# First projection of lane 0: order of rotations, square sums, key sums, minima and the gating of lane 1

## The chip, the cores and the metric

The kernel runs on the 8 cores of one Trainium2 chip. Each core takes two of the 16 batch elements; the cores do not talk to each other. The metric is the device time of the slowest core in microseconds (us). TensorE multiplies and transposes, VectorE, ScalarE and GpSimd do the elementwise work, SyncE issues the transfers. Each engine runs its own instructions in program order, and engines wait for each other through semaphores (counters).

## What is computed

Per batch element x has 512 rows of 256. A modulated layer norm goes into a first attention G (one head of 256 columns), whose output is gated and added. A second modulated norm goes into two layers of a local attention with 8 heads of 64 and a gated feed-forward part:

```python
h = _layernorm(x) * (1 + ca) + sa
x = x + ga * _L0_attn_ref(h, ...)            # stage G
h = _layernorm(x) * (1 + cb) + sb
x = x + gb * _L0_ffn_ref(h, ...)             # two layers
# a layer:
q, k, v = split(shift_token(x) @ wqkv)
q, k = rotary_xpos(l2norm(q) * qs, l2norm(k) * ksc)
x = x + local_attention(q, k, v) @ wo        # windows of 128 keys, this and the one before
h = layernorm(shift_token(x)); a, g = split(h @ w1 + b1)
x = x + (a * gelu(g)) @ w2 + b2
```

l2norm divides each head of q and k by the root of its sum of squares. As a division by one number per row and head it can follow the rotation.

## The kernel before

**Lanes and stages.** A core works on two lanes (its batch elements) of 4 tiles of 128 rows. `first_G` does stage G of lane 0. `Q_beside_G` (passes o = 0, lane g = 1) lays the first projection of lane 0 beside stage G of lane 1; this is the place of the change. Then follow, for each pass o = 0 to 3 (two lanes by two layers), `S(o)`, the local attention, and `Q_beside_F`, the next pass's projection beside this pass's feed-forward part. All engines run these same lists of pieces; each engine has its own function for a piece, or none. The order in a list is thus the program order on every engine.

**A projection.** For each tile t, TensorE makes q, k and v in banks 0, 1, 2 (L806, 6 products each, written as 18 matmuls per tile; `q_proj_q`, `q_proj_k`, `q_proj_v`). ScalarE squares q and k (L1087) and copies v (L1100). VectorE sums the squares per head (`q_sum`, L1405) and rotates: `rotate` writes bank times cosine into `rot` (L1420) and bank halves times sine into `sine` (L1422, two instructions), first for q, then for k; `q_rot_k` ends with the q sum, `rot` plus `sine` (L1432). GpSimd takes the power -0.5 of the sums (`q_proj`, L1717 and L1719, result `rn`) and then adds the two parts of k (`q_rot_k`, L1724, the key sum). VectorE multiplies q and k by `rn` (`q_fin`, L1440, "the normalising" of a tile below). TensorE turns q and k (`q_turn`, L826 and L831), ScalarE copies them out (L1109, L1111). TensorE's next q may be written once q is rotated, the next k once k is. After tile 0 GpSimd also splits the weight wo in two parts (`wo_parts`, L1668 and L1671) before it goes on to tile 1.

**Lane 1's stage G beside it.** Values with a bias on VectorE (L1310, L1311), multiplied by a gate on GpSimd (`g_proj`, L1612, 4 instructions, "the gating"); the norm of lane 0's result on VectorE (`g_norm`, L1288, 4 instructions); scores on TensorE (L746), minima on VectorE (L1317, L1320), exponentials on ScalarE (L1052), transposes of the probabilities (L756, copied at L1058), weighting of the values (L772), output adds (`g_out`, L1333).

**Local attention.** `S(o)` on VectorE goes over 16 groups n of two heads: the masked minimum of n (L1452, two halves), one over the sums and the scaling of the exponentials of n - 2 (L1457, L1465). TensorE makes the scores of n and n + 1 together (L853); ScalarE the exponentials (L1120). TensorE turns the last tile of q and k only at n = 3, behind the first two pairs of scores. `mask_min` of groups 4 and up waits for scores that need that turned tile.

Of the kernel before, what the change touches and what calls it, by code (L numbers as in the profile page):

```python
# [24 lines left out]
ALU = mybir.AluOpType  # L25
# [16 lines left out]
def build(nc, x_spill, x_in, w_q, b_q, w_k, b_k, w_v, b_v, w_out, b_out, wqkv, q_scale, k_scale, wo, ln_g, ln_b,  # L42
# [4 lines left out]
    T = N // P  # L47
# [17 lines left out]
    with ExitStack() as ctx:  # L65
# [182 lines left out]
        def nth(o, per_pass, k):  # L248

            return o * per_pass + k  # L250
# [82 lines left out]
        def pieces(**own):  # L333
            nothing = lambda *a: None
            p = {name: own.get(name, nothing) for name in PIECES}

            p["q_proj"] = lambda o, t: (p["q_proj_q"](o, t), p["q_proj_k"](o, t), p["q_sum"](o, t), p["q_proj_v"](o, t))
            p["q_rot"] = lambda o, t: (p["q_rot_q"](o, t), p["q_rot_k"](o, t))
            if "g_pT" not in own:
                p["g_pT"] = lambda g: [p["g_pT_tile"](g, t) for t in range(T)]  # L340
            return p
# [29 lines left out]
        def Q_beside_G(p, o, g):  # L371

            p["g_stats"](0)
            p["g_query"](g)
            p["g_proj"](g)
            p["g_norm"](0)
            p["g_score"](g, 0, 1)
            p["q_load"](o)
            p["g_score"](g, 1, 3)
            p["g_sim"](g, 0, 2)  # L380
            p["q_proj"](o, 0)
            p["q_rot"](o, 0)
            p["g_score"](g, 3, T)
            p["g_sim"](g, 2, T)
            p["q_fin"](o, 0)
            p["q_proj"](o, 1)
            p["q_rot"](o, 1)
            p["g_pT"](g)
            p["q_turn"](o, 0)
            p["g_pv"](g, 0)  # L390
            p["q_fin"](o, 1)
            p["q_proj"](o, 2)
            p["q_rot"](o, 2)
            p["g_out"](g, 0)
            p["q_turn"](o, 1)
            p["q_fin"](o, 2)
            p["q_proj"](o, 3)
            p["q_rot"](o, 3)
            p["g_pv"](g, 1)
            p["g_out"](g, 1)  # L400
            p["q_turn"](o, 2)
            p["q_fin"](o, 3)

        def Q_beside_F(p, o, f):

# [816 lines left out]
        def _(dve):  # L1222
# [205 lines left out]

            def q_rot_k(o, t):
                rotate(o, t, (1,))  # L1430
                dve.wait_ge(rot_ready, nth(o, 8, 2 * t + 1))
                dve.tensor_tensor(rot[:, t % 2, 0], rot[:, t % 2, 0], (first_sine if o and t == 0 else sine)[:, 0], ALU.add).then_inc(q_ready, 1)  # L1432

# [49 lines left out]
            def S(o):  # L1483

                for n in range(NSIM + LAG_V + 1):
                    if n < NSIM:
                        mask_min(o, n)
                    if 2 <= n < NSIM + 2:
                        one_over_sums(o, n - 2)
                    if 2 <= n < NSIM + 2:  # L1490
                        normalise(o, n - 2)
                    if o < PASSES - 1 and n == NSIM + LAG_V:
                        sum_squares(o + 1, 0)
                        rotate(o + 1, 0, (0,))
                    w = {LAG_V + 5: 0, LAG_V + 9: 1, NSIM + LAG_V - 2: 2, NSIM + LAG_V: 3}.get(n)
                    if w is not None and not (o == LAST and w == T - 1):
                        oT_rest(o, w)
                    if o == LAST and n == NSIM + LAG_V - 1:
                        f_stats(o, 0, 0)
                        f_stats(o, 0, 1)  # L1500
                    w = {LAG_V + 9: 0, LAG_V + 12: 1, NSIM + LAG_V - 1: 2}.get(n)
                    if w is not None:
                        f_wo(o, w)

                    t = ({6: 0, 12: 1, 19: 2} if o == LAST else {3: 0, 6: 1, 9: 2, 13: 3}).get(n)
                    if o and t is not None:
                        f_w2(o - 1, t)
                    if o < PASSES - 1 and n == NSIM + 1:
                        q_load(o + 1)

                    if o == 0 and n == 2:
                        dve.wait_ge(g_y, nth_g(1, 2, 2))
                    if o == 0 and n in (2, 3):
                        for t in (2 * n - 4, 2 * n - 3):
                            g_tile_stats(1, 1, t)
                    if o == 0 and n == 4:
                        g_tiles_joined(1, 1)
                    if o == 0 and 7 <= n < 7 + T:
                        g_tile_normalised(1, 1, f_sb[1], g_ln2, n - 7)
# [79 lines left out]
        def _(pool):  # L1599
# [92 lines left out]
            def g_proj(g):  # L1692

                v = g_v[g]
                pool.wait_ge(g_v_ready, nth_g(g, 4, 4))
                by_tile(v, v, row(g, 0), ALU.mult).then_inc(v_gated, 1)

            def g_stats(g):
# [21 lines left out]

            def q_rot_k(o, t):

                pool.wait_ge(rot_ready, nth(o, 8, 2 * t + 2))
                pool.tensor_tensor(rot[:, t % 2, 1], rot[:, t % 2, 1], (first_sine if o and t == 0 else sine)[:, 1], ALU.add).then_inc(ksum_ready, 1)  # L1724
                if o == t == 0:
                    wo_parts(0)
# [106 lines left out]
```

## Time and profile before

| what | value |
|---|---|
| timed runs, slowest core | 425.15 us median of 2 (425.13 to 425.17) |
| the profiled execution | 425.91 us |
| its slowest core, first to last instruction | 423.8 us (cores 416.7 to 423.8) |
| TensorE busy | 395.0 us, 93% |
| VectorE busy | 296.8 us, 70% |
| ScalarE busy | 219.9 us, 52% |
| GpSimd busy | 172.8 us, 41% |
| chain that ended last, by engine | TensorE 60%, VectorE 21%, GpSimd 5% |

Busy time is a mean over stages with different limits, and matmuls are pipelined, with ends that are modelled. What the change is worth is read from its stretch alone, 64 to 114 us. In a timeline a line has the start in us, the busy time in us, the engine, the line of the kernel, the operation, output<-inputs with their shapes, the number of instructions, and in brackets the idle time of the engine before it with what ended it; "issue" there means that the profile shows no releaser. Instructions overlap a little, so the cost of one in a row of them is the distance of the starts. The granted clock is that of TensorE as a share of full speed (2.4 GHz; its lower level is 1.2).

### The profile page before, as it was taken

What the parts mean: (1) busy time and instruction counts of PE and PEld (TensorE: products, weight loads), DVE (VectorE), ACT (ScalarE), POOL (GpSimd) and SP (SyncE); (2) the same over time, 40 slices, a digit from 0 to 9 for tenths busy, and PEclk for the clock granted to TensorE, in tenths of its full rate; (3) what the DMA queues carried; (4) which work ended last, traced back from release to release, by engine and by line L of the source; (5) the groups of instructions that cost most, each with busy time, mean ns of one, the idle gap of its engine ahead of it and who ended that gap; (6) DMA issues with size and microseconds to landing.
All of it is one profiled execution on the core that took longest, in us unless ns stands there. A gap on an engine that the chain in (4) does not pass through costs nothing.

```text
span 423.8 us, 7003 instructions; the slowest of 8 cores (416.7 to 423.8 us)
## 1 busy us (share of the span) xinstructions
PE 395.0 (93%) x2424; PEld 306.3 (72%) x2424; DVE 296.8 (70%) x891; ACT 219.9 (52%) x543; POOL 172.8 (41%) x190
## 2 busy tenths in 40 slices
PE   5999998989788998999999999999998998998896
PEld 2866874677467886777798777778986775787784
DVE  3225768759888599776976888688499777844543
ACT  1045222443599438348972553799437358843320
POOL 1010547666200999610624587133059610000490
PEclk9579899999769999999999999999999999999999
DMA  5954411000100004000040100003200000000011
GB/s 165 285 125 108 132 51 49 1 2 1 50 2 1 14 14 149 2 0 1 2 135 19 57 2 0 0 2 109 73 12 2 1 0 2 2 12 9 6 51 49
DMA packets 22195, 17.96 MB, mean 42 GB/s; under 512 B 9932, under 2 KB 20112, under 8 KB 22160
## 3 DMA queue, kind: packets, MB, share of 16 engines
q1 hardware_dynamic: 22160, 17.52, 14.2%
q8 instruction: 19, 0.31, 0.3%
q14 instruction: 16, 0.13, 0.1%
HBM read 14.37 MB, written 2.10 MB: 39 GB/s over the span
## 4 chain that ended last, share of the span: by engine, by line
PE 60%; DVE 21%; POOL 5%; issue 5%; DMA 4%; ACT 3%; SPq 1%; DVEq 0%; POOLq 0%; ACTq 0%
PE bank L977 9%; PE bank L999 9%; PE bank L869 6%; PE bank L853 6%; PE bank L806 5%; PE bank L885 4%; PE bank L936 4%; PE bank L772 3%; DVE share_b L1440 2%; DMA half_shift<-f 2%; DVE ss L1405 2%; POOL rn L1719 2%; PE bank L718 2%; DVE share_a L1452 2%; DMA f<-in_L_attn_w_k_dram 2%
## 5 line engine op out<-in xcount | busy, mean ns | idle before, releaser
L806 PE MATMUL bank<-wqkv_sb,hTq 128*128 128x512 f32 x288 | 72.0, 400 | 2.0 <-DVE share_b L1422 1.7
L977 PE MATMUL bank<-hTf,w_sb 128*128 128x512 f32 (+1 forms) x330 | 66.7, 353 | 3.3 <-DVE hTf L1396 1.5
L1120 ACT ACTIVATE share_a<-share_a,lowest 128x256 f32<-128x256 f32 (+1 forms) x128 | 60.2, 473 | 11.8 <-DVE lowest L1452 11.6
L806 PEld LDWEIGHTS bank<-wqkv_sb,hTq 128*128 128x128 f32 x288 | 52.7, 188 | 16.1 <-DVE share_b L1422 3.8
L977 PEld LDWEIGHTS bank<-hTf,w_sb 128*128 128x128 f32 x330 | 52.5, 189 | 14.2 <-DVE hTf L1396 2.8
L1452 DVE CUSTOM_DVE_ANT_0 share_a<-bank,mask 128x256 f32<-128x256 f32 (+1 forms) x128 | 44.2, 385 | 12.6 <-PE bank L853 12.0
L1719 POOL TENSOR_TENSOR rn<-ss,minus_half 128x16 f32<-128x16 f32 x16 | 46.9, 2930 | 1.3
L1465 DVE TENSOR_SCALAR share_a<-share_a,rs 128x256 f32<-128x256 f32 (+1 forms) x128 | 42.0, 370 | 2.3
L869 PE MATMUL bank<-ident,share_a 128*128 128x128 f32 x224 | 37.8, 292 | 5.1 <-ACT share_b L1130 3.5
L869 PEld LDWEIGHTS bank<-ident,share_a 128*128 128x128 f32 x224 | 25.6, 145 | 19.1 <-issue 10.3
L1130 ACT ACTIVATE share_b<-bank 128x512 f32<-128x512 f32 (+1 forms) x64 | 33.9, 529 | 9.6 <-PE bank L869 9.6
L1605 POOL TENSOR_TENSOR rstd<-mv,eps_t 128x2 f32<-128x2 f32 (+1 forms) x12 | 2.4, 196 | 89.1 <-DVEq L1548 65.6
L853 PE MATMUL bank<-kT_area,qT 64*128 64x256 f32 (+1 forms) x256 | 38.6, 405 | 0.0
L853 PEld LDWEIGHTS bank<-kT_area,qT 64*128 64x128 f32 x256 | 24.7, 200 | 8.9 <-issue 5.9
L885 PE MATMUL bank<-share_b,v_sb 128*64 128x128 f32 x448 | 28.0, 276 | 0.0
L1717 POOL TENSOR_SCALAR ss<-ss 128x16 f32<-128x16 f32 x16 | 6.4, 400 | 50.3 <-DVE ss L1405 50.3
L1612 POOL TENSOR_TENSOR f<-f,mod_bc 128x256 f32<-128x256 f32 x24 | 17.7, 770 | 21.7 <-PE bank L789 21.4
L885 PEld LDWEIGHTS bank<-share_b,v_sb 128*64 128x64 f32 x448 | 24.1, 137 | 2.5 <-issue 1.7
L1087 ACT ACTIVATE share_b<-bank 128x512 f32<-128x512 f32 x26 | 15.0, 602 | 20.9 <-PE bank L806 20.9
L1619 POOL TENSOR_TENSOR w_sb<-w_st,w_sb 128x256 fp32r<-128x256 f32 (+1 forms) x24 | 17.2, 749 | 18.5 <-ACT w_sb L1180 18.5
L1120 ACT ACTIVATION_READ_ACCUMULATOR share_a<-share_a,lowest 128x1 f32 x128 | 24.3, 190 | 0.0
L1405 DVE TENSOR_REDUCE ss<-share_b 128x16 f32<-128x1024 f32 x13 | 15.8, 1213 | 12.0 <-ACT share_b L1087 12.0
(179 smaller groups left out, 762.2 us busy)
## 6 DMA issues: line engine op xcount, KB each, us to landing
w_st<-in_L_ffn_wqkv_dram SPq DMA_DIRECT2D x2, 1536.0 KB, 11.3
w_st<-in_L_ffn_w_dram SPq DMA_DIRECT2D x4, 640.0 KB, 4.9
w_sb<-in_L_ffn_w_dram SPq DMA_DIRECT2D x2, 640.0 KB
x<-in_L_attn_x_dram SPq DMA_DIRECT2D x2, 512.0 KB, 6.6
share_a<-in_L_wmod_dram SPq DMA_DIRECT2D x1, 1024.0 KB, 13.1
x_spill<-x SPq DMA_DIRECT2D x2, 512.0 KB, 2.9
attn_wT<-in_L_ffn_wo_dram SPq DMA_DIRECT2D x2, 512.0 KB, 4.8
w_st<-x_spill SPq DMA_DIRECT2D x2, 512.0 KB, 4.9
```

The costliest lines, as they stand in the source:

```text
L806: last = pe.matmul(ps[j][:], hTq[:, a, c, tile(t)], wqkv_sb[:, b, c, j * INNER:(j + 1) * INNER], start=(n == 0), stop=(n == len(TERMS) - 1))
L853: last = pe.matmul(sim_bank(k, h)[:, sim_cols(k, keys.stop - keys.start)], qT[rows, m, tile(w)], kT[rows, m, keys], start=True, stop=True)
L869: last = pe.transpose(prob_bank(n)[:, tile(a)], prob[:, w % 2, m, h, tile(j)], ident[:])
L885: last = pe.matmul(pv_bank[h * DH:(h + 1) * DH, tile(m)], v_sb[:, w - 1 + j, (2 * m + h) * DH:(2 * m + h + 1) * DH], probT[:, w % 2, h, (2 ...
L977: last = pe.matmul(w1_bank(o, k)[:, 0:width], w1_sb[:, b, q, at:at + P], hTf[:, a, q, tokens], start=(n == 0), stop=(n == len(TERMS) - 1))
L999: last = pe.matmul(w2_bank(o, t)[:, 0:D], u_chunk(o, c)[u_rows(c), tile(t)], w2_sb[u_rows(c), c, :], start=(c == 0), stop=(c == UC - 1))
L1120: act.activation(keys, keys, ACT.Exp, bias=lowest[:, k:k + 1], scale=-1.0, accum_out=sums[:, k:k + 1]).then_inc(exp_ready, 1)
L1130: act.activation(probT[:, w % 2, :, 2 * m * P + first:2 * (m + 1) * P], prob_bank(n)[:, 0:2 * width].rearrange("p (h k) -> p h k", h=2), A ...
L1405: dve.tensor_reduce(ss[:, t, :], src.rearrange("p (h d) -> p h d", d=DH), AX.X, ALU.add).then_inc(ss_ready, 1)
L1452: dve.tensor_tensor_reduce(prob[:, w % 2, m, h, lo:2 * P], sim_bank(n, h)[:, sim_cols(n, width)], mask[:, lo:2 * P], 1.0, HIGHEST, ALU.add ...
L1465: last = dve.tensor_scalar(keys, keys, rs[:, 2 * n + h:2 * n + h + 1], None, ALU.mult)
L1719: pool.tensor_tensor(rn[:, t, :], ss[:, t, :], minus_half[:, 0:2 * HEADS], ALU.pow).then_inc(rn_ready, 1)
```

## The change

Four edits. (1) In `Q_beside_G` a new piece `q_proj_turn` puts VectorE's rotation of q ahead of the square sum, and the rotation of k behind it, for tiles 0 to 2; tile 3 gets the plain order. (2) For tiles 2 and 3 of pass 0 the key sum is done by VectorE, ahead of the q sum, and GpSimd does none. (3) The normalising of tile 3 moves from the end of the projection into `S(0)`, ahead of the masked minimum of group 2. Also the turning of lane 0's tile 0 moves ahead of the transposes of the fourth probability tile of lane 1. (4) GpSimd's gating of lane 1 waits until VectorE has normalised the four tiles of lane 0.

```diff
+            p["q_proj_turn"] = lambda o, t: (p["q_proj_q"](o, t), p["q_proj_k"](o, t), p["q_proj_v"](o, t), p["q_rot_q"](o, t), p["q_sum"](o, t), p["q_rot_k"](o, t))
...
-            p["q_proj"](o, 0)
-            p["q_rot"](o, 0)
+            p["q_proj_turn"](o, 0)
             p["g_score"](g, 3, T)
             p["g_sim"](g, 2, T)
             p["q_fin"](o, 0)
-            p["q_proj"](o, 1)
-            p["q_rot"](o, 1)
-            p["g_pT"](g)
+            p["q_proj_turn"](o, 1)
+            for t in range(T - 1):
+                p["g_pT_tile"](g, t)
             p["q_turn"](o, 0)
+            p["g_pT_tile"](g, T - 1)
             p["g_pv"](g, 0)
             p["q_fin"](o, 1)
-            p["q_proj"](o, 2)
-            p["q_rot"](o, 2)
+            p["q_proj_turn"](o, 2)
...
             p["q_turn"](o, 2)
-            p["q_fin"](o, 3)
...
             def q_rot_k(o, t):
                 rotate(o, t, (1,))
+                if o == 0 and t >= 2:
+                    dve.wait_ge(rot_ready, nth(o, 8, 2 * t + 2))
+                    dve.tensor_tensor(rot[:, t % 2, 1], rot[:, t % 2, 1], sine[:, 1], ALU.add).then_inc(ksum_ready, 1)
...
                 for n in range(NSIM + LAG_V + 1):
+                    if o == 0 and n == 2:
+                        q_fin(0, T - 1)
                     if n < NSIM:
                         mask_min(o, n)
...
                 pool.wait_ge(g_v_ready, nth_g(g, 4, 4))
+                pool.wait_ge(g_ln2, nth_g(0, 4, 4))
                 by_tile(v, v, row(g, 0), ALU.mult).then_inc(v_gated, 1)
...
             def q_rot_k(o, t):
 
+                if o == 0 and t >= 2:
+                    return
                 pool.wait_ge(rot_ready, nth(o, 8, 2 * t + 2))
```

VectorE's program order for tile 2, from the normalising of tile 1 on, before the change:

```order
L1440 TENSOR_TENSOR share_b<-share_b,rn 128x1024
L1405 TENSOR_REDUCE ss<-share_b 128x16
L1420 TENSOR_TENSOR share_b<-bank,tab 128x512
L1422 TENSOR_TENSOR share_b<-bank,tab 128x8x32 x2
L1420 TENSOR_TENSOR share_b<-bank,tab 128x512
L1422 TENSOR_TENSOR share_b<-bank,tab 128x8x32 x2
L1432 TENSOR_TENSOR share_b<-share_b 128x512
```

And in the changed kernel, where the lines are numbered one or two apart (`rot`, `sine` and the squares lie in `share_b`):

```order
L1442 TENSOR_TENSOR share_b<-share_b,rn 128x1024
L1419 TENSOR_TENSOR share_b<-bank,tab 128x512
L1421 TENSOR_TENSOR share_b<-bank,tab 128x8x32 x2
L1404 TENSOR_REDUCE ss<-share_b 128x16
L1419 TENSOR_TENSOR share_b<-bank,tab 128x512
L1421 TENSOR_TENSOR share_b<-bank,tab 128x8x32 x2
L1432 TENSOR_TENSOR share_b<-share_b 128x512
L1434 TENSOR_TENSOR share_b<-share_b 128x512
```

The square sum stands between the two rotations, and the key sum (L1432 there) has come in ahead of the q sum (L1434).

VectorE where the projection meets `S(0)`: the last rotation of k, the q sum, lane 1's output adds, the normalising of tile 3 and the masked minima (ISA rows), before:

```order
L1432 TENSOR_TENSOR share_b<-share_b 128x512
L1333 SCALAR_TENSOR_TENSOR x_52<-bank,grs,x_52 128x256 x2
L1440 TENSOR_TENSOR share_b<-share_b,rn 128x1024
L1452 ISA share_a,lowest<-bank,mask 128x128
L1452 ISA lowest 128x1
```

And with the change, after the same output adds:

```order
L1332 SCALAR_TENSOR_TENSOR x_52<-bank,grs,x_52 128x256 x2
L1454 ISA share_a,lowest<-bank,mask 128x128
L1454 ISA lowest 128x1
L1454 ISA share_a,lowest<-bank,mask 128x128
L1454 ISA lowest 128x1
L1454 ISA share_a,lowest<-bank,mask 128x128
L1454 ISA lowest 128x1
L1454 ISA share_a,lowest<-bank,mask 128x128
L1454 ISA lowest 128x1
L1442 TENSOR_TENSOR share_b<-share_b,rn 128x1024
```

The normalising has moved behind four halves, which are the masked minima of groups 0 and 1.

## Rows read from the trace of the kernel before

**Rows 1.** The cores' spans and mean granted clock, cores 6 and 2.

```profile
core 2: 416.7 us, clock 0.986
...
core 6: 423.8 us, clock 0.964
```

**Rows 2.** Chain of waits, 60 to 100 us: start, us, engine, output, line.

```profile
64.93 2.52 DVE f L1288 x4
...
76.43 1.22 DVE ss L1405
...
96.40 2.93 POOL rn L1719
```

**Rows 3.** VectorE's timeline: start, us, line, operation, output<-inputs, [idle before <-releaser].

```profile
83.31 1.21 DVE L1440 TENSOR_TENSOR share_b<-share_b,rn 128x1024 f32<-128x1024 f32 x1
...
91.74 1.22 DVE L1440 TENSOR_TENSOR share_b<-share_b,rn 128x1024 f32<-128x1024 f32 x1 [2.20 <-POOL share_b L1724]
94.65 1.22 DVE L1405 TENSOR_REDUCE ss<-share_b 128x16 f32<-128x1024 f32 x1 [1.68 <-ACT share_b L1087]
95.79 0.68 DVE L1420 TENSOR_TENSOR share_b<-bank,tab 128x512 f32<-128x512 f32 x1
...
98.31 0.68 DVE L1432 TENSOR_TENSOR share_b<-share_b 128x512 f32<-128x512 f32 x1
98.91 0.17 DVE L1326 RECIPROCAL grs<-gsum 128x4 f32<-128x4 f32 x1
...
100.69 1.22 DVE L1440 TENSOR_TENSOR share_b<-share_b,rn 128x1024 f32<-128x1024 f32 x1 [0.70 <-issue]
...
108.16 1.23 DVE L1440 TENSOR_TENSOR share_b<-share_b,rn 128x1024 f32<-128x1024 f32 x1 [1.21 <-issue]
109.30 0.28 DVE L1452 CUSTOM_DVE_ANT_0 share_a<-bank,mask 128x128 f32<-128x128 f32 x1
...
109.72 0.29 DVE L1452 CUSTOM_DVE_ANT_0 share_a<-bank,mask 128x128 f32<-128x128 f32 x1
...
113.68 0.41 DVE L1452 CUSTOM_DVE_ANT_0 share_a<-bank,mask 128x256 f32<-128x256 f32 x1
```

**Rows 4.** TensorE's timeline around the last projections and the first scores.

```profile
97.19 4.45 PE L806 MATMUL bank<-wqkv_sb,hTq 128*128 128x512 f32 x18 [0.94 <-DVE share_b L1422]
...
109.44 0.65 PE L826 MATMUL bank<-ident,share_b 128*128 128x128 f32 x4 [2.38 <-DVE share_b L1440]
```

**Rows 5.** VectorE's timeline, the normalising of lane 1 early in the program.

```profile
23.49 1.38 DVE L1288 TENSOR_SCALAR hn<-x,mv,rstd 128x256 f32<-128x256 f32 x4 [1.46 <-POOL rstd L1607]
```

**Rows 6.** GpSimd's timeline: gating of lane 1, a key sum, the split of wo.

```profile
65.01 3.01 POOL L1612 TENSOR_TENSOR hn<-hn,mod_bc 128x256 f32<-128x256 f32 x4 [2.41 <-DVE hn L1311]
...
81.09 1.29 POOL L1724 TENSOR_TENSOR share_b<-share_b 128x512 f32<-128x512 f32 x1
...
83.46 3.71 POOL L1671 TENSOR_TENSOR wo_low<-attn_wT,wo_sb 128x256 fp32r<-128x256 f32 x4
```

**Rows 7.** ScalarE's timeline: the squares of tile 0, the third exponential.

```profile
75.33 1.07 ACT L1087 ACTIVATE share_b<-bank 128x512 f32<-128x512 f32 x2
...
112.34 0.39 ACT L1120 ACTIVATE share_a<-share_a,lowest 128x128 f32<-128x128 f32 x1
```

**Rows 8.** VectorE's timeline further on, core 6 first, then two of core 2.

```profile
146.92 1.21 DVE L1405 TENSOR_REDUCE ss<-hn 128x16 f32<-128x1024 f32 x1
...
99.61 1.23 DVE L1440 TENSOR_TENSOR share_b<-share_b,rn 128x1024 f32<-128x1024 f32 x1 [1.21 <-issue]
...
138.21 1.21 DVE L1405 TENSOR_REDUCE ss<-hn 128x16 f32<-128x1024 f32 x1
```

**Rows 9.** Windows, core 6 twice, then core 2: busy per engine, granted clock, DMA.

```profile
100.00:120.00 20.00, 15.89 (x88) 11.23 (x86) 17.49 (x71) 11.36 (x39) 6.31 (x6) 0.77 0.08 27
340.00:360.00 20.00, 18.65 (x113) 13.15 (x112) 15.01 (x70) 14.02 (x48) 1.14 (x1) 1.00 0.00 1
...
340.00:360.00 20.00, 17.95 (x117) 12.19 (x116) 14.91 (x74) 15.96 (x56) 0.00 (x0) 0.91 0.00 1
```

## The prediction

> **What bounds it now.** The page's head gives the frame: of the profiled execution's cores, core 6 is the slowest with 423.8 us [rows 1]; the timed runs had a median of 425.15 us, and this execution took 425.91 us with what lies around the span. I work out a saving inside the span and take it off the median. The saving counts one for one only if what follows the changed stretch moves with it. The change touches the program from lane 1's gating (65 us) to the first attention windows of lane 0 (about 114 us).
>
> First I read the chain of waits. It enters this stretch at VectorE's four normalisings of lane 0 (64.93 us, 2.52 us together), passes through the square sum at 76.43 us, and from 96.40 us through GpSimd's inverse roots of 2.93 us [rows 2]. So VectorE and its partners ScalarE and GpSimd are the bound here, not TensorE. Then I read VectorE's timeline, where the idle time ahead of an operation shows what it missed: the normalising of tile 1 stood 2.20 us for GpSimd's key sum, that of tile 2 0.70 us, that of tile 3 1.21 us [rows 3]. TensorE's timeline shows it waiting on the same operations: 2.38 us for the last normalising, and 0.94 us for a rotation ahead of the fourth projection [rows 4].
>
> **Gating behind the norm.** The same four 128x256 normalisings took 1.38 us earlier in the program, with GpSimd idle [rows 5]. The ones in question took 2.52 us, and GpSimd's gating of lane 1 ran from 65.01 us for 3.01 us, beside them [rows 2, 6]. After the change the gating starts when they end, at 66.3 us instead of 67.45. Saved: **1.2 us** on the transposes of lane 0, the split, the first minima and the first projection. The gating itself ends at 69.3 us, and GpSimd's next job slips 0.6 us, into slack: it has nothing to do before the first square sum.
> The Trainium skill, SBUF — State Buffer, "Who interferes with whom", says that such a tensor_scalar and a GpSimd operation exclude one another for the length of an instruction; the two durations agree with it.
>
> **Rotations ahead of square sums.** ScalarE squares q and k from 75.33 us, 0.49 us apart [rows 7]. The sum needs both, the rotation of q only the first, so tile 0 starts another 0.5 us earlier: 74.75 us instead of 76.43. By the starts of tile 2's rows the sum costs 95.79 - 94.65 = 1.14 us on VectorE, a rotation half of 98.31 - 95.79, so 1.26, the q sum 98.91 - 98.31 = 0.60 [rows 3]. Their order changes no total; the price of the change is that GpSimd gets each sum 1.26 us later after VectorE's start. I replay tile by tile, times after against before:
> - Tile 0: rotation of q to 76.0, sum to 77.15, rotation of k 78.4, q sum 79.0. Gain 1.7 us. GpSimd's root ends at 80.6, its key sum (1.29 us [rows 6]) at 81.9, and the normalising starts at 81.95 instead of 83.31: gain 1.4. TensorE's next projection no longer waits for a rotation.
> - Tile 1: the two score minima now run ahead of that normalising, from 79.0 us, so the squares come by 83.1 and the rotations end at 87.35: gain 2.2. But GpSimd must first split wo (3.71 us from 83.46 for the low parts alone [rows 6]) and only then does the root of tile 1. It moves with the first key sum, by 0.45 us: the normalising of tile 1 starts at 91.3 instead of 91.74 us [rows 3]. The rest of the gain turns into a longer wait here, about 4 us.
> - Tile 2: on TensorE, lane 1's values follow as soon as two probability tiles are copied (84.65), and need 3.5 us; the third projection starts at 88.15, its squares are there at 91.9, and VectorE no longer waits for them. It begins at 92.45 instead of 94.65. With the key sum on it (below) it ends at 97.45, gain 1.5. GpSimd's root of this tile ends at 98.3, and with no key sum behind it the normalising can start at 98.5 instead of 100.69: gain 2.2.
> - Tile 3: rotations, sum and both adds from 99.65 to 104.7; lane 1's output adds run 104.7 to 105.6: gain 1.4 (they stand behind the same work now, from 106.1). TensorE's fourth projection starts at 93.8 instead of 97.19 [rows 4], and the first score products can start at 103.5, ahead of VectorE.
>
> **Key sums on VectorE.** A 128x512 add of the same form takes 0.60 us there from start to start, and one that waits for the rotation just ahead adds some 0.1: 0.7 us each, 1.4 for two, already in the times above. On GpSimd such a sum took 1.29 us [rows 6], between the root and the normalising.
> The add runs beside GpSimd's roots. One add of this form (98.31 us, 0.68 us) began inside the root of 96.40 to 99.33 us and was not longer [rows 2, 3], so I take no wait for it.
> The same section of the Trainium skill's SBUF — State Buffer has it that a VectorE operation with two inputs in SBUF waits out a GpSimd one that reads SBUF. Against the root, the row disagrees; this is the first rival below.
>
> **First minima ahead of the last normalising.** Now the normalising of tile 3 starts at 108.16 after 1.21 us of idle, the first masked minimum at 109.30, the fifth at 113.68 [rows 3]. After: minima 0 and 1 from 105.6 to 106.45, inside the time of tile 3's root (done by about 105.7), then the normalising to 107.6, then the same work of 113.68 - 109.30 = 4.38 us less the two minima (109.72 - 109.30 = 0.42 each [rows 3]). The fifth comes at 107.6 + 3.5 = 111.1: **2.6 us** earlier. That is 1.4 us from the stretch above and 1.2 us, the idle time that is gone. ScalarE's first exponentials run during the normalising, so the third, at 112.34 now [rows 7], comes about 3 us earlier and is no new bound. TensorE waits some 3 us for the last tile, as it does now (2.38 us).
>
> **Beyond.** Does 2.6 us survive? From the start of tile 3's normalising to the next lane's square sum it is 146.92 - 108.16 = 38.76 us on core 6 and 138.21 - 99.61 = 38.60 on core 2 [rows 3, 8], 8.5 us earlier in time. So nothing at a fixed time (a weight load) holds this stretch. The granted clock is at its lower level for a part of it (0.77 of full over 100 to 120 us on core 6 [rows 9]), but VectorE is the busy engine there (17.49 of 20 us). I count nothing for the clock.
> Sum: -2.6 us, 425.15 - 2.6 = **422.5 us**. For the profiled execution's own time it would be 425.91 - 2.6 = 423.3.
> Bounds: at least the norm's 1.2 us should stay (423.9); at most the 3.7 us by which the first minimum moves (421.4).
>
> **Rivals.**
> - The key sums block on VectorE (slower). If each add waits for the end of the root beside it: at 96.2 us until 98.3, and the same again on tile 3, 2.1 us each, 4.2 in all, then 422.5 + 4.2 = 426.7. It decides from 1.3 us per add: above that the change loses. For it: the norm shows that the two engines can exclude one another. Against it: the 0.68 us add inside a root. 4 in 100.
> - GpSimd keeps the pace. Tile 1 shows how: its root gates VectorE, and if the roots of tiles 2 and 3 gate likewise, because the square sums come later in each tile, only the norm's gain is left: 425.15 - 1.2 = 423.9. Against it: VectorE's own idle time there is 0.70 and 1.21 us, and half of it was GpSimd's add, now gone. 13 in 100.
> - A stretch of low clock late in the run hits the slowest core. Core 2 had one (0.91 of full over 340 to 360 us), core 6 did not (1.00) [rows 9]. From the next lane's square sum to the end core 6 needs 423.8 - 146.92 = 276.9 us, core 2 416.7 - 138.21 = 278.5 [rows 1, 8]: 1.6 us. On core 6 it would give 422.5 + 1.6 = 424.1. This is chance of place, which any shift may throw. 10 in 100.
> - More than I count: the windows behind the first are TensorE's and ScalarE's in part, and if all of the first minimum's 3.7 us stays, 421.4. 9 in 100.
>
> **Chances.** The forecast (gain 1.9 to 3.3 us, 421.8 to 423.3) has 64 in 100, the rivals 36. The range of 421.3 to 424.3 leaves out the slower case and the tails of the others. A difference of 2% is 8.5 us, about what a measurement of this kernel can tell from no change; no case reaches it: within 2% 98 in 100, faster and slower by more than that 1 each.
>
> **What would show it.** VectorE's four normalisings of lane 0 at about 1.4 us with GpSimd's gating behind them; rotations ahead of each square sum; a wait of about 4 us ahead of tile 1's normalising, for GpSimd's key sum; tile 3's normalising between minima 1 and 2, with no idle time ahead of it; key sums of 0.68 us. Wrong would be: an add on VectorE that is longer or idles beside a root; idle time ahead of the third masked minimum; the next lane's square sum less than 2 us earlier relative to the gating's start, or a wait behind it that takes the gain back.

## The result and the profile after

The changed kernel took 422.81 us (median of 40 runs), the kernel before 424.85 us (39 runs beside them). The ratio is **0.995, 95% interval 0.9935 to 0.9966**, so 2.1 us (1.4 to 2.8) were saved of the 2.6 forecast. The time lies in the predicted range, 0.3 us from the forecast. Ratios leave out executions in which a die ran at a lower granted clock than usual and took some per cent longer.

The profiled execution took 422.8 us. The cores' spans and clocks, fastest and slowest (core 1 has the same span as core 3), which answer to [rows 1]:

```profile
core 2: 414.4 us, clock 0.991
core 3: 421.0 us, clock 0.972
```

The slowest core went from 423.8 to 421.0 us, but that difference is no measure of the change. Core 3 began its four normalisings of lane 0 at 63.02 us, core 6 of the kernel before at 64.84, and nothing that the diff touches lies ahead of them; over the cores of the kernel before this start spreads from 56.3 to 64.8 us. From here on every time is therefore **counted from the start of those four normalisings** ("the origin") on its own core. On that scale the cores of these two kernels agree within 0.04 us up to tile 2's normalising.

VectorE's timeline on core 3 of the changed kernel. The rows answer to [rows 2, 3, 5, 8]:

```profile
63.02 1.38 DVE L1287 TENSOR_SCALAR f<-x,mv,rstd 128x256 f32<-128x256 f32 x4
...
67.29 1.86 DVE L1383 TENSOR_SCALAR hTq<-u_more,mod_col 128x512 fp32r<-128x512 f32 x2
...
73.31 0.69 DVE L1419 TENSOR_TENSOR share_b<-bank,tab 128x512 f32<-128x512 f32 x1 [1.34 <-ACT share_b L1086]
...
78.35 0.22 DVE L1319 SCALAR_TENSOR_TENSOR gnb<-gmn,g_r 128x1 f32<-128x1 f32 x1
...
79.27 1.25 DVE L1319 SCALAR_TENSOR_TENSOR gnb<-gmn,g_r 128x1 f32<-128x1 f32 x1
80.60 1.97 DVE L1442 TENSOR_TENSOR share_b<-share_b,rn 128x1024 f32<-128x1024 f32 x1
...
89.81 1.23 DVE L1442 TENSOR_TENSOR share_b<-share_b,rn 128x1024 f32<-128x1024 f32 x1 [2.99 <-POOL share_b L1731]
90.95 0.68 DVE L1419 TENSOR_TENSOR share_b<-bank,tab 128x512 f32<-128x512 f32 x1
...
94.72 0.69 DVE L1432 TENSOR_TENSOR share_b<-share_b 128x512 f32<-128x512 f32 x1
95.33 0.69 DVE L1434 TENSOR_TENSOR share_b<-share_b 128x512 f32<-128x512 f32 x1
...
96.93 1.22 DVE L1442 TENSOR_TENSOR share_b<-share_b,rn 128x1024 f32<-128x1024 f32 x1
...
103.05 0.87 DVE L1332 SCALAR_TENSOR_TENSOR x<-bank,grs,x 128x256 f32<-128x256 f32 x2
103.83 0.28 DVE L1454 CUSTOM_DVE_ANT_0 share_a<-bank,mask 128x128 f32<-128x128 f32 x1
...
104.67 1.22 DVE L1442 TENSOR_TENSOR share_b<-share_b,rn 128x1024 f32<-128x1024 f32 x1
...
109.15 0.41 DVE L1454 CUSTOM_DVE_ANT_0 share_a<-bank,mask 128x256 f32<-128x256 f32 x1
...
142.52 1.21 DVE L1404 TENSOR_REDUCE ss<-hn 128x16 f32<-128x1024 f32 x1
```

Core 6 of the kernel before had here, and a little later:

```profile
64.84 2.59 DVE L1288 TENSOR_SCALAR f<-x,mv,rstd 128x256 f32<-128x256 f32 x4
...
70.34 1.59 DVE L1384 TENSOR_SCALAR hTq<-u_more,mod_col 128x512 fp32r<-128x512 f32 x2
...
73.94 0.68 DVE L1320 SCALAR_TENSOR_TENSOR gnb<-gmn,g_r 128x1 f32<-128x1 f32 x1
```

The norm takes 1.38 us instead of 2.59. The idle times of 0.70 and 1.21 us ahead of the normalisings of tiles 2 and 3 [rows 3] are gone, the one ahead of tile 1 has grown from 2.20 to 2.99. Two things had not been foreseen: a normalising of 1.97 us, and a bias of lane 1's scores (`gnb`, 128x1) that takes 1.25 us at one place and 0.22 at the next. GpSimd's timeline beside it answers to [rows 6] and shows why:

```profile
64.54 2.78 POOL L1616 TENSOR_TENSOR hn<-hn,mod_bc 128x256 f32<-128x256 f32 x4 [3.77 <-DVE f L1287]
67.28 6.06 POOL L1616 TENSOR_TENSOR f<-f,mod_bc 128x256 f32<-128x256 f32 x8
...
79.22 1.29 POOL L1731 TENSOR_TENSOR share_b<-share_b 128x512 f32<-128x512 f32 x1
80.45 1.04 POOL L1672 CAST wo_sb<-attn_wT 128x1024 fp32r<-128x1024 f32 x1
81.57 3.66 POOL L1675 TENSOR_TENSOR wo_low<-attn_wT,wo_sb 128x256 fp32r<-128x256 f32 x4
...
85.53 2.93 POOL L1724 TENSOR_TENSOR rn<-ss,minus_half 128x16 f32<-128x16 f32 x1
88.43 1.29 POOL L1731 TENSOR_TENSOR share_b<-share_b 128x512 f32<-128x512 f32 x1
...
93.96 2.93 POOL L1724 TENSOR_TENSOR rn<-ss,minus_half 128x16 f32<-128x16 f32 x1
...
100.14 2.93 POOL L1724 TENSOR_TENSOR rn<-ss,minus_half 128x16 f32<-128x16 f32 x1
```

The `gnb` of 1.25 us lies over the key sum of 79.22 us and ends with it. The normalising of 1.97 us (80.60 to 82.57 us) begins inside the cast that opens the split of wo (80.45 to 81.49 us) and runs on into the first of the four subtractions (L1675). In the kernel before, the same normalising took 1.21 us [rows 3], though it lay beside the split too: there it began at 83.31 us, just ahead of the subtractions of 83.46 us [rows 6], and the first of them was the one that took long. Shortest, median and longest of the four, in ns, on core 6:

```profile
L1671 POOL TENSOR_TENSOR wo_low<-attn_wT,wo_sb x4: 722/726/1653, 83.5 to 86.4; 128x256 fp32r<-128x256 f32 x4
```

From 79.22 to 89.72 GpSimd has no gap: key sum, split, root and key sum of tile 1 stand back to back, and the normalising of tile 1 waits for the last.

Milestones in us from the origin. "Predicted" are the times of the prediction less 64.84; core 6 is that of the kernel before.

| VectorE starts | before, core 6 | predicted | after, core 3 |
|---|---|---|---|
| tile 0's first operation | 11.59 | 9.91 | 10.29 |
| normalising of tile 0 | 18.47 | 17.11 | 17.58 |
| normalising of tile 1 | 26.90 | 26.46 | 26.79 |
| tile 2's first operation | 29.81 | 27.61 | 27.93 |
| normalising of tile 2 | 35.85 | 33.66 | 33.91 |
| first masked minimum | 44.46 | 40.76 | 40.81 |
| normalising of tile 3 | 43.32 | 41.61 | 41.65 |
| fifth masked minimum | 48.84 | 46.26 | 46.13 |
| next lane's first square sum | 82.08 | 79.48 | 79.50 |

### The profile page after: what moved, and what is told of

Read it like the earlier page. It is cut to its first block, busy times and chain, and to the rows that moved or that the text cites. A ratio compares the mean times of both kernels' runs of the same rounds, so it can differ in the third digit from the quotient of the medians.

```text
span 421.0 us, 7004 instructions; the slowest of 8 cores (414.4 to 421.0 us)
## 1 busy us (share of the span) xinstructions
PE 392.4 (93%) x2424; PEld 305.4 (73%) x2424; DVE 298.5 (71%) x893; ACT 220.1 (52%) x543; POOL 169.9 (40%) x188
## 4 chain that ended last, share of the span: by engine, by line
PE 56%; DVE 21%; POOL 6%; DMA 6%; issue 4%; ACT 4%; SPq 1%; DVEq 0%; POOLq 0%; ACTq 0%
PE bank L976 10%; PE bank L998 9%; PE bank L868 5%; PE bank L852 5%; PE bank L805 4%; PE bank L935 4%; PE bank L884 4%; DMA half_shift<-f 4%; DVE share_b L1442 2%; PE bank L717 2%; POOL rn L1724 2%; DVE share_b L1421 2%; DVE ss L1404 2%; DMA share_a<-in_L_wmod_dram 2%; DVE share_b L1419 2%
## 5 line engine op out<-in xcount | busy, mean ns | idle before, releaser
L805 PE MATMUL bank<-wqkv_sb,hTq 128*128 128x512 f32 x288 | 72.9, 402 | 1.7 <-DVE share_b L1421 1.0
L1467 DVE TENSOR_SCALAR share_a<-share_a,rs 128x256 f32<-128x256 f32 (+1 forms) x128 | 42.1, 371 | 2.3
L852 PE MATMUL bank<-kT_area,qT 64*128 64x256 f32 (+1 forms) x256 | 36.1, 383 | 0.0
L852 PEld LDWEIGHTS bank<-kT_area,qT 64*128 64x128 f32 x256 | 23.4, 190 | 8.3 <-issue 5.5
L1421 DVE TENSOR_TENSOR share_b<-bank,tab 128x256 f32<-128x256 f32 x64 | 23.8, 413 | 0.0
```

The source lines that it names most:

```text
L805: last = pe.matmul(ps[j][:], hTq[:, a, c, tile(t)], wqkv_sb[:, b, c, j * INNER:(j + 1) * INNER], start=(n == 0), stop=(n == len(TERMS) - 1))
L852: last = pe.matmul(sim_bank(k, h)[:, sim_cols(k, keys.stop - keys.start)], qT[rows, m, tile(w)], kT[rows, m, keys], start=True, stop=True)
L1421: last = dve.tensor_tensor(halves(terms[:, j])[:, :, 1 - s, :], halves(ps[j][:])[:, :, s, :], tab[:, layer, 2 * j + 1, t:t + 1, s * DH // ...
L1467: last = dve.tensor_scalar(keys, keys, rs[:, 2 * n + h:2 * n + h + 1], None, ALU.mult)
```

## The experiments

All are read on this scale, as means over the cores at a mean clock above 0.94. Each row is one execution. "N" is the last row, the next lane's first square sum; the fifth minimum is the last row but one.

| kernel | norm, us | tile 0 | tile 1 | tile 2 | tile 3 | first min. | fifth min. | N |
|---|---|---|---|---|---|---|---|---|
| before | 2.59 | 18.46 | 26.89 | 35.84 | 43.31 | 44.45 | 48.83 | 82.26 |
| after | 1.37 | 17.58 | 26.79 | 33.91 | 41.65 | 40.81 | 46.48 | 79.58 |
| e1b gate alone | 1.38 | 17.64 | 26.07 | 35.02 | 42.16 | 43.30 | 47.68 | 80.67 |
| e3 rotations alone | 2.59 | 18.38 | 27.59 | 36.02 | 43.48 | 44.62 | 49.00 | 81.97 |
| e4 minima alone | 2.59 | 18.45 | 26.88 | 35.82 | 43.30 | 42.01 | 47.98 | 81.03 |
| e2 after less gate | 2.59 | 18.38 | 27.59 | 34.71 | 42.45 | 41.61 | 47.00 | 79.98 |
| e5 after less key sums | 1.37 | 17.57 | 26.79 | 35.21 | 42.36 | 41.39 | 47.39 | 80.45 |
| e6 after less minima | 1.38 | 17.57 | 26.79 | 33.91 | 40.81 | 41.94 | 46.32 | 79.70 |
| e7 key sum of tile 1 too | 1.38 | 17.57 | 25.47 | 32.76 | 40.56 | 39.72 | 45.40 | 78.66 |
| e11 e7, split late | 1.38 | 17.56 | 24.80 | 32.76 | 40.52 | 39.68 | 46.05 | 79.44 |
| e13 e11 less minima | 1.38 | 17.57 | 24.80 | 32.76 | 39.66 | 40.85 | 45.90 | 79.25 |
| e12 all key sums, split at tile 1 | 1.37 | 17.11 | 24.50 | 32.49 | 40.33 | 39.43 | 45.01 | 78.32 |

**One edit alone.** e1 to e4 ran on one chip, beside 19 runs of the kernel before (median 435.37 us), some 10 us above its times on other chips. A ratio here is known to about 0.5%, which is 2 us, so the edits are told apart by the milestones and not by the times.

The gate:

```diff
                 pool.wait_ge(g_v_ready, nth_g(g, 4, 4))
+                pool.wait_ge(g_ln2, nth_g(0, 4, 4))
                 by_tile(v, v, row(g, 0), ALU.mult).then_inc(v_gated, 1)
```

> The kernel before with edit 4 alone: GpSimd's gating of lane 1 waits until VectorE has normalised lane 0. N below is the time from the start of these four normalisings to the next lane's first square sum, mean of the 8 cores; it is 82.26 us in the kernel before and 79.58 in the changed one. Theory A (the norm's 1.2 us stay whole, since GpSimd's row of jobs from the first root to tile 1's key sum moves with it): the four normalisings take 1.37 us instead of 2.59, tile 1's normalising comes 1.2 us earlier, N = 81.1, time about 424. Rival B (the saving is swallowed ahead of tile 1's normalising, which in the changed kernel moved by only 0.1 us): tile 1's normalising stays at 26.9 us behind the norm's start, N = 82.2, no change.

Measured 437.06 us, ratio 1.0017 (0.9953 to 1.008). In its trace the granted clock was 0.90 to 0.92 on all eight cores. The norm took 1.38 us and tiles 0 and 1 came at 17.60 and 26.02 us, but from tile 2 on (36.34 us) the milestones have nothing at that clock to be held against. So the kernel was run again, once:

> The kernel of e1_gate_only once more: on all eight cores of that run the granted clock was low (0.90 to 0.92 of full), and the kernel before has no trace at that clock. N as there, taken from cores with a clock over 0.95. Theory A': the saving reaches tile 1's normalising less a part (26.0 us behind the norm's start against 26.89 before, as e1_gate_only showed), and from there on moves all: tile 2's at 35.0 instead of 35.84, the fifth minimum at 48.0 instead of 48.83, N = 81.4. Rival B: TensorE's part of the pace (the squares of tile 2) takes it back: tile 2's at 35.8, N = 82.2.

Measured 428.85 us beside 431.53. VectorE, core 0:

```profile
61.81 1.38 DVE L1288 TENSOR_SCALAR f<-x,mv,rstd 128x256 f32<-128x256 f32 x4
...
66.18 1.76 DVE L1384 TENSOR_SCALAR hTq<-u_more,mod_col 128x512 fp32r<-128x512 f32 x2
...
69.94 0.79 DVE L1320 SCALAR_TENSOR_TENSOR gnb<-gmn,g_r 128x1 f32<-128x1 f32 x1
...
72.55 1.22 DVE L1405 TENSOR_REDUCE ss<-share_b 128x16 f32<-128x1024 f32 x1 [1.82 <-ACT share_b L1087]
```

The norm gains its 1.2 us, but the first square sum comes 72.55 - 61.81 = 10.74 us behind the origin instead of 11.59: 0.85 earlier. 0.37 us are lost on the way: L1384 takes 1.76 us instead of 1.59, the last `gnb` 0.79 instead of 0.68, and a little is lost ahead of them. Both lie beside GpSimd's second gating of 6 us. They did so before as well (70.34 to 74.62 us, the gating from 68.67 to 74.59), so they are not newly covered; what differs is where in a gating instruction each of them begins. Tiles 1 and 2 come 0.8 us earlier than before, as theory A' has it. From tile 3 to the fifth minimum it is 1.15 us and at N 1.6, which is 0.3 and 0.7 more than it has; no run shows why. In the changed kernel without the gate the two operations are shorter again:

> The changed kernel without edit 4. Theory A: the four normalisings take 2.6 us again, all behind them 1.2 us later, N = 80.8 against 79.58. Rival B: only the part ahead of tile 1's normalising is later, N = 79.6.

434.74 us (no ratio of its own; kernel before 435.37). VectorE, core 0:

```profile
62.67 2.59 DVE L1287 TENSOR_SCALAR f<-x,mv,rstd 128x256 f32<-128x256 f32 x4
...
68.16 1.58 DVE L1383 TENSOR_SCALAR hTq<-u_more,mod_col 128x512 fp32r<-128x512 f32 x2
...
71.75 0.68 DVE L1319 SCALAR_TENSOR_TENSOR gnb<-gmn,g_r 128x1 f32<-128x1 f32 x1
```

1.86 - 1.58 = 0.28 us and 0.81 - 0.68 = 0.13 (the second `gnb` of the changed kernel, at 71.17 us, took 0.81): 0.4 of the norm's 1.2. N is 79.98 us, between the two theories (80.8 and 79.6). Beside the other edits the gate is worth 0.8 us from tile 0 to tile 3 (18.38 to 17.58, 27.59 to 26.79, 42.45 to 41.65), 0.5 at the fifth minimum and 0.4 at N.

The rotations ahead of the square sums:

```diff
+            p["q_proj_turn"] = lambda o, t: (p["q_proj_q"](o, t), p["q_proj_k"](o, t), p["q_proj_v"](o, t), p["q_rot_q"](o, t), p["q_sum"](o, t), p["q_rot_k"](o, t))
...
-            p["q_proj"](o, 1)
-            p["q_rot"](o, 1)
-            p["g_pT"](g)
+            p["q_proj_turn"](o, 1)
+            for t in range(T - 1):
+                p["g_pT_tile"](g, t)
             p["q_turn"](o, 0)
+            p["g_pT_tile"](g, T - 1)
```

> The kernel before with edit 1 alone: rotations of q ahead of the square sums, and the turning of lane 0's first tile ahead of the fourth probability transposes. Theory A (rotations ahead delay GpSimd: the sum of tile 0 is 1.26 us later behind VectorE's start, which is itself 0.5 us earlier, so GpSimd's row of jobs up to tile 1's key sum is 0.8 us later; the wait for the squares of tile 2 goes, but GpSimd's root and key sum then gate tile 2): tile 1's normalising at 27.7 us behind the norm's start instead of 26.89, tile 2's at 36.2 instead of 35.84, N = 82.7, slightly slower. Rival B (as the prediction took it, the rotations save time on their own: 1.0 us from tiles 0 to 2): N = 81.3.

436.46 us, ratio 1.0011 (0.9965 to 1.0057). On VectorE of core 3 the waits ahead of the normalisings of tiles 1, 2 and 3:

```profile
83.50 1.23 DVE L1440 TENSOR_TENSOR share_b<-share_b,rn 128x1024 f32<-128x1024 f32 x1 [2.99 <-POOL share_b L1724]
...
91.92 1.23 DVE L1440 TENSOR_TENSOR share_b<-share_b,rn 128x1024 f32<-128x1024 f32 x1 [1.95 <-issue]
...
99.38 1.23 DVE L1440 TENSOR_TENSOR share_b<-share_b,rn 128x1024 f32<-128x1024 f32 x1 [1.20 <-issue]
```

Each rotation moved ahead only lets VectorE wait longer for GpSimd: 2.99 and 1.95 us instead of 2.20 and 0.70. Tile 1 comes 0.7 us **later**, since GpSimd's row starts from a sum that stands 1.26 us of rotation behind and only 0.5 us earlier squares ahead. Alone, this edit costs 0.2 us from tile 2 to the fifth minimum. N is 0.3 us earlier all the same, where theory A has it 0.4 later; that part is not explained.

The first minima ahead of the last normalising:

```diff
                 for n in range(NSIM + LAG_V + 1):
+                    if o == 0 and n == 2:
+                        q_fin(0, T - 1)
```

> The kernel before with edit 3 alone: the masked minima of groups 0 and 1 ahead of tile 3's normalising. Theory A (VectorE's idle time of 1.21 us there is filled with two minima of 0.42 us): tile 3's normalising stays at 43.3 us behind the norm's start, the fifth minimum comes at 48.0 instead of 48.83, N = 81.4. Rival B (TensorE and ScalarE set the pace there: the turned tile 3 comes no earlier): N = 82.3.

437.17 us, beside the same 435.37. The milestones are those of cores 0 and 1, the only ones at a clock above 0.94; VectorE, core 0:

```profile
105.19 1.23 DVE L1439 TENSOR_TENSOR share_b<-share_b,rn 128x1024 f32<-128x1024 f32 x1 [0.38 <-issue]
...
110.00 0.42 DVE L1451 CUSTOM_DVE_ANT_0 share_a<-bank,mask 128x256 f32<-128x256 f32 x1 [0.24 <-PE bank L852]
```

The idle 1.21 us ahead of the normalising shrinks to 0.38, and the fifth minimum comes 0.85 us earlier, with a short wait for scores ahead of it that was not there before.

**One edit taken away.** The next three and e1b ran once each on one chip.

```diff
-                if o == 0 and t >= 2:
-                    dve.wait_ge(rot_ready, nth(o, 8, 2 * t + 2))
-                    dve.tensor_tensor(rot[:, t % 2, 1], rot[:, t % 2, 1], sine[:, 1], ALU.add).then_inc(ksum_ready, 1)
...
-                if o == 0 and t >= 2:
-                    return
```

> The changed kernel with the key sums of tiles 2 and 3 on GpSimd again (edit 2 undone). Theory A (GpSimd's row root, key sum is what both normalisings wait for): tile 2's normalising at 35.2 us behind the norm's start instead of 33.91, tile 3's at 42.6 instead of 41.65, N = 80.4 against 79.58. Rival B (VectorE is the bound, so that its two adds of 0.7 us cost what GpSimd's cost): N = 79.6 or less.

427.74 us. The key sums are back on GpSimd, 1.29 us each behind the root. VectorE, core 2:

```profile
94.46 1.23 DVE L1439 TENSOR_TENSOR share_b<-share_b,rn 128x1024 f32<-128x1024 f32 x1 [1.95 <-issue]
```

The 1.95 us of e3 are back ahead of tile 2. Its normalising is 1.30 us later than in the changed kernel, tile 3's 0.71, N 0.87. Without the key sums edit 1 is a loss at tile 2 beside the gate too (35.21 us here, 35.02 in e1b). What it adds once the key sums are on VectorE is not shown: no run has the other edits without it.

```diff
             p["q_turn"](o, 2)
+            p["q_fin"](o, 3)
...
-                    if o == 0 and n == 2:
-                        q_fin(0, T - 1)
```

> The changed kernel with tile 3's normalising ahead of the masked minima again (edit 3 undone). Theory A (edits 2 and 3 remove the same wait: with the key sum on VectorE the root of tile 3 is done before VectorE has finished lane 1's output adds, so nothing idles there): tile 3's normalising at 40.8 us behind the norm's start, the fifth minimum at 46.1 to 46.5, N = 79.6, no change. Rival B (as the prediction summed it: edit 3 brings 1.2 us): N = 80.8.

425.16 us. VectorE, core 2, has the normalising of tile 3 ahead of the minima again:

```profile
102.57 1.21 DVE L1443 TENSOR_TENSOR share_b<-share_b,rn 128x1024 f32<-128x1024 f32 x1
103.71 0.28 DVE L1455 CUSTOM_DVE_ANT_0 share_a<-bank,mask 128x128 f32<-128x128 f32 x1
```

**There is no idle time ahead of it.** It follows the output adds at 102.57 - 61.76 = 40.81 us, exactly where the changed kernel puts its first minimum. With the key sums on VectorE the root of tile 3 ends (100.14 + 2.93 = 103.07 us on core 3 of the changed kernel) before lane 1's output adds do (the first minimum behind them starts at 103.83), so there is nothing left for the moved minima to fill. The fifth minimum comes at 46.3 on all cores (46.48 in the mean with edit 3), N at 79.70 against 79.58: edit 3 is worth 0.1 us at N in this kernel, less than the cores of one execution differ (0.5 and 1.0), though alone it is worth 0.85 at the fifth minimum and 1.2 at N.

**Further on the same road.** Tile 1's key sum on VectorE as well:

```diff
-                if o == 0 and t >= 2:
+                if o == 0 and t >= 1:
```

> The changed kernel with the key sum of tile 1 on VectorE too, where VectorE idles 2.99 us for it. Theory A (GpSimd's row is the bound at tile 1): tile 1's normalising at 25.5 us behind the norm's start instead of 26.79, tile 2's at 32.8 instead of 33.91, N = 78.5. Rival B (the squares of tile 2, behind TensorE, are the next bound and take most of it): tile 2's at 33.7, N = 79.4.

425.64 us. VectorE, core 0:

```profile
89.35 1.23 DVE L1442 TENSOR_TENSOR share_b<-share_b,rn 128x1024 f32<-128x1024 f32 x1 [0.96 <-POOL rn L1724]
```

Theory A holds (25.5, 32.8 and 78.5 us). The wait ahead of tile 1 falls from 2.99 to 0.96 us. Of the 1.32 us won there 1.15 are left at tile 2 and 0.92 at N (78.66). Now the split of wo behind tile 3's root:

```diff
+                if o == 0 and t == T - 1:
+                    wo_parts(0)
...
-                if o == t == 0:
-                    wo_parts(0)
```

> The kernel of e7_keysum_from1 with the split of wo on GpSimd moved behind the root of tile 3. Theory A (the split blocks VectorE's normalising of tile 0, which takes 1.97 us beside it and 1.23 elsewhere, and nothing else waits for it): that normalising takes 1.23 us, tile 1's comes at 24.8 us behind the norm's start instead of 25.48, tile 2's at 32.2 instead of 32.77, as the squares behind TensorE hold it, and N = 78.1 against 78.66. Rival B (moved behind tile 3, the split lies beside the scaling of the exponentials and blocks VectorE there for as much): the operations of L1467 beside it are longer, the fifth minimum comes no earlier than in e7_keysum_from1 (45.4), N = 78.7 or more.

427.51 us, beside 431.52 for the kernel before, as for the next two. VectorE, core 0:

```profile
82.52 1.22 DVE L1442 TENSOR_TENSOR share_b<-share_b,rn 128x1024 f32<-128x1024 f32 x1
...
91.65 0.69 DVE L1419 TENSOR_TENSOR share_b<-bank,tab 128x512 f32<-128x512 f32 x1 [0.68 <-ACT share_b L1086]
...
107.24 1.51 DVE L1467 TENSOR_SCALAR share_a<-share_a,rs 128x128 f32<-128x128 f32 x2
```

and GpSimd:

```profile
104.89 3.77 POOL L1675 TENSOR_TENSOR wo_low<-attn_wT,wo_sb 128x256 fp32r<-128x256 f32 x4
```

Tile 0's normalising is back at 1.22 us, tile 1 gains 0.67 more. But at tile 2 VectorE now waits for squares (0.68 us), so that tile stays at 32.76, and beside the moved split the scaling of L1467 takes 1.51 us instead of 0.48. N is 0.8 us worse than in e7, as rival B has it: the moved block costs more in the attention than it saves in the projection. Undoing the order of the minima on top of that (the diff of e6):

> The kernel of e11_from1_wo_late with edit 3 undone. In the changed kernel the fifth minimum comes 46.1 us behind the norm's start on five cores, but 47.0 to 47.1 on the three others, and at 46.3 on all eight without edit 3. Theory A (edit 3 puts TensorE's turning of tile 3 and its scores, slow where the clock is at its lower level, on the path): with it undone the fifth minimum comes within 0.1 us on all cores (44.8 to 45.1), N = 78.1, spread under 0.6 us. Rival B (the idle time ahead of tile 3's normalising comes back, as GpSimd's root is late for the earlier VectorE): idle time of 0.3 us or more ahead of it, N = 78.5.

426.49 us. The fifth minimum comes within 0.06 us at one place on all cores (45.88 to 45.94), N at 79.25. Undoing edit 3 thus costs nothing here either (N 0.2 us earlier than in e11), but theory A's times (44.8 to 45.1 and 78.1 us) were missed by 0.8 and 1.2. That N did not come as early as expected goes with the scaling beside the split (1.16 us here), which was not tried apart. Last, all key sums on VectorE and the split behind tile 1's root:

```diff
-                if o == 0 and t >= 1:
+                if o == 0 and t >= 0:
...
+                if o == 0 and t == 1:
+                    wo_parts(0)
```

> The changed kernel with all four key sums on VectorE and the split of wo behind the root of tile 1. Theory A (without GpSimd's key sum of tile 0 the last scalar operation of lane 1's minima, 1.25 us beside it, takes 0.3; 0.7 us for the add itself): tile 0's normalising at 17.2 us behind the norm's start instead of 17.58 and 1.23 us long, tile 1's at 24.4, N = 77.9. Rival B (the added 0.7 us outweighs the block, and VectorE's key sum of tile 2 is blocked by the split): tile 0's normalising not earlier than 17.6, a key sum of over 1.2 us, N = 78.6 or more.

424.81 us, N 78.32, the best of all, though 0.4 us behind theory A's 77.9. Timed in rounds with the kernel before:

> The same kernel as in the run before with all key sums of the first projection on VectorE and the gates' remainder behind tile 1's root, now timed in rounds against the kernel before. Theory A: what the next lane's first square sum gains over the kernel before (82.26 - 78.32 = 3.9 us behind the start of lane 0's four normalisings) reaches the end, so the ratio is 1 - 3.9/424.9 = 0.991 (0.988 to 0.994), against 0.995 for the change as it was made. Theory B: the last 1.2 us of it are lost on the way, as the slowest core is the one with the late low clock and the cores' ends spread by more than that: ratio 0.994 to 0.996, not to be told from the change as made. The next lane's first square sum again at 78.3 (77.3 to 78.8), the fifth minimum at 45.0, tile 1's normalising at 24.5.

Two of its six runs count by the rule given with the result, 420.63 and 421.84 us, beside six of the eleven of the kernel before, 425.30 to 428.13 (median 425.76). That is 0.988 to 0.991 of it, too few runs for an interval. Milestones as in e12 (N 78.36, tile 1 at 24.51). The first theory's ratio is met, but two runs can't exclude the second. VectorE, core 1:

```profile
77.89 0.22 DVE L1319 SCALAR_TENSOR_TENSOR gnb<-gmn,g_r 128x1 f32<-128x1 f32 x1
78.02 1.22 DVE L1442 TENSOR_TENSOR share_b<-share_b,rn 128x1024 f32<-128x1024 f32 x1
...
85.41 2.04 DVE L1442 TENSOR_TENSOR share_b<-share_b,rn 128x1024 f32<-128x1024 f32 x1 [0.91 <-POOL rn L1724]
```

With no key sum on GpSimd the last `gnb` of lane 1 is at 0.22 us again (1.25 in the changed kernel); with the split behind tile 1's root it is tile 1's normalising that is longer (2.04 us), not tile 0's; it begins at 85.41 us, inside the cast of 85.34 us (1.04 us).

## Why the prediction was right, and where it was not

- **Gate, 1.2 us: half right.** The norm gained 1.21 us (2.59 to 1.38) as costed. The step "GpSimd's next job slips 0.6 us, into slack" failed: the slack was GpSimd's own. VectorE's L1384 and `gnb`, which now meet the second gating earlier in it, take 0.3 to 0.4 us more. The term was 0.8 us at the projection (e1b, e2), not 1.2.
- **Rotations, tiles 0 and 1: the term was mis-sized by those 0.4 us.** Tile 0 began 1.30 us earlier instead of 1.7, its normalising 0.9 instead of 1.4. Tile 1's normalising gained 0.11 us instead of 0.45. The forecast had its mechanism (sum later on GpSimd, the split behind it), and e3 shows its sign: alone, rotations ahead make tile 1 0.7 us later. The wait forecast as about 4 us was 2.99: tile 0's normalising began 0.5 us later than forecast and took 1.97 us instead of some 1.2, while tile 1's began only 0.3 later. The `gnb` of 1.25 us cost nothing of its own, as it ended with the key sum that the normalising needs anyway.
- **Tiles 2 and 3: right.** Tile 2's normalising gained 1.94 us (forecast 2.2), tile 3's 1.67 (1.7), the first minimum 3.65 (3.7). e5 shows that it needs the key sums: without them tile 2 is 1.30 us later. The rival that GpSimd keeps the pace is out, but by little: at tile 2 the root ends at 96.89 us (93.96 + 2.93) and the normalising begins at 96.93.
- **Key sums on VectorE, 0.7 us each, no wait beside the root: right.** 0.69 us, 0.61 from start to start, and 0.1 ahead of them, with the root of 93.96 to 96.89 us running. The blocking rival is out.
- **First minima ahead: right sum, wrong cause.** The fifth minimum came 2.71 us earlier on core 3 (2.6 forecast), but the prediction put 1.2 of it to edit 3, as "the idle time that is gone". e6 shows that this idle time is gone without edit 3, which adds 0.1 us at N. The prediction's own times say so: with tile 3's root "done by about 105.7" and the output adds by 105.6 hardly any idle time is left to fill. The root was in fact done earlier still, 40.05 us from the origin (103.07 - 63.02), where 105.7 means 40.9. That the sum held is luck in this step: the 1.2 us came from another edit than the one they were put down to. The two edits empty the same gap, so their gains don't add: the single effects at N are 1.6 (gate), 0.3 (rotations), 1.2 (minima), and with 0.9 for the key sums beside the others (e5) that would be 4.0, where the kernel gained 2.7.
- **"I count nothing for the clock": failed on three of the eight cores.** There the scores of group 4 come while TensorE is at its lower level. TensorE, cores 3 (first two rows) and 1:

```profile
105.95 0.66 PE L825 MATMUL bank<-ident,share_b 128*128 128x128 f32 x4 [2.72 <-DVE share_b L1442]
...
106.97 1.13 PE L852 MATMUL bank<-kT_area,qT 64*128 64x256 f32 x8
...
105.33 1.12 PE L825 MATMUL bank<-ident,share_b 128*128 128x128 f32 x4 [2.75 <-DVE share_b L1442]
...
107.23 2.08 PE L852 MATMUL bank<-kT_area,qT 64*128 64x256 f32 x8
```

and VectorE on core 1:

```profile
109.53 0.42 DVE L1454 CUSTOM_DVE_ANT_0 share_a<-bank,mask 128x256 f32<-128x256 f32 x1 [0.92 <-PE bank L852]
```

The eight scores take 2.08 us at a granted clock of 0.50 (1.2 GHz) over 105.3 to 109.3 us, 1.13 us at 1.00 (2.4 GHz) on core 3. Cores 0, 2 and 7 are as core 3 (1.13 to 1.14 us), cores 4 and 5 as core 1 (1.96 and 2.08), and on core 6 the clock falls within them (1.66). So on cores 1, 4 and 5 the fifth minimum stands at 46.95 to 47.12 us instead of 46.13: 0.8 to 1.0 us of the 2.6 are missing there, and cores 1 and 5 are still the last at N (80.1 against 79.1 to 79.6). In both cases TensorE had waited some 2.7 us for the last normalising. The low level as such is not new: in the kernel before these scores took 1.77 to 2.08 us on all eight cores, and in e6 1.99 to 2.08 on three, yet all cores agree at the fifth minimum, as there the scores are done before VectorE asks for them. With edit 3 they come so late that they are on the path. One execution each shows that; what decides which core is hit stays open.
- **The sum: right.** N moved by 2.68 us in the mean, 2.6 forecast; timed 2.1 (1.4 to 2.8). The interval holds the 2.7 too, so whether the half microsecond between them is lost further on is open. The rival of more than counted is out: the first minimum's 3.65 us did not stay. From N to the end a core needs 276.7 to 277.1 or 278.4 to 278.8 us, before and after, four of eight cores each: the rival of the late low clock is real, changes cores from run to run, and in the profiled run it hit the slowest. Its 2.8 us are made of 1.8 (origin), 2.6 (N) and -1.6 (this stretch).

## What to carry to other kernels

Before adding up the gains of several edits, ask which idle gap each one empties. Two edits that empty the same gap give it once, and only taking one away shows which still earns its place. Moving work ahead of an operation that a slower engine waits for was a loss here while that engine had no gap in its row (e3); look first for work to take off that engine (here the key sums). When a block is moved off one instruction, look at what it lands beside; its slack on its own engine does not make it free. And where two operations exclude each other, see which begins first: the loss may sit on the engine with time to spare, or on the one that everything waits for.

## What the runs showed of the hardware

- Whether VectorE is held up depends on what GpSimd does, not on it being busy. Two 128x128 scalings took 1.51 us beside the subtractions of the split instead of 0.48, a 128x1024 multiply 1.97 to 2.04 us when it began inside a cast of 1.04 us instead of 1.22, a 128x1 `gnb` 1.25 beside a key sum instead of 0.22. Beside the root (a power of 128x16 over 2.93 us) the 128x512 add took 0.69 us, no longer than a rotation of that size (0.68). The Trainium skill, SBUF — State Buffer, "Who interferes with whom", has it that a VectorE instruction with two inputs in SBUF contends with a GpSimd one that reads SBUF; the multiply and `gnb`, which have two such inputs, agree beside the cast and the key sum; beside the root the add, which has them too, does not.
- Which of the two engines pays depends on which began first. In the kernel before, the multiply of tile 0 began 0.15 us ahead of the first subtraction of the split: it took its 1.21 us, and the subtraction 1.65 instead of 0.73.
- A single instruction can wait far longer than it runs: the `gnb` of one element per partition lost 1.0 us, nearly all of the 1.29 us key sum beside it.
- The same program after the same wait of 2.7 us had TensorE at full clock on four cores for the next scores, at half on three, and on one it fell within them.
